# A graph layer on one core: more of the node stream run behind the last edge quad, and gathers of node rows finished earlier

**Profiler page.** How to read it: one execution, slowest core, us unless ns; L and a number is a source line. 1 busy time by engine, 2 the same in 40 slices (tenths; PEclk the granted TensorE clock), 3 DMA queues, 4 the chain that set the end, 5 groups by cost and what they waited for, 6 DMA issues and landing times.

```text
span 1413.3 us, 19159 instructions
## 1 busy us (share of the span) xinstructions
PE 1218.8 (86%) x5619; PEld 831.8 (59%) x5619; DVE 1128.2 (80%) x3437; ACT 942.7 (67%) x1867; POOL 1048.0 (74%) x804
## 2 busy tenths in 40 slices
PE   7878888889888888888888888884599999999993
PEld 2224566666666666666666666663376767666672
DVE  8998999999999999999999999993145545454542
ACT  0005899998999999999998999994243434344340
POOL 8877777777677777777777677754188888888886
PEclk9988999999999999999999999997799999999997
DMA  9999899998999999999998999994578787777765
GB/s 307 363 367 350 267 302 303 307 307 251 301 301 301 304 309 305 300 302 311 302 298 253 304 298 301 301 294 80 165 126 144 130 144 131 144 140 134 143 102 56
DMA packets 168873, 348.04 MB, mean 246 GB/s; under 512 B 20960, under 2 KB 105920, under 8 KB 168768
## 3 DMA queue, kind: packets, MB, share of 16 engines
q1 hardware_dynamic: 96640, 268.78, 55.8%
q0 software_dynamic: 72128, 78.02, 33.3%
HBM read 163.21 MB, written 183.53 MB: 245 GB/s over the span
## 4 chain that ended last, share of the span: by engine, by line
DVE 44%; POOL 23%; issue 15%; DMA 13%; PE 2%; ACT 1%; SPq 0%; DVEq 0%; POOLq 0%; ACTq 0%
POOL out_rows L434 19%; DVE stats L802 11%; DVE hs L978 10%; DMA segment_sums<-row_now,add_idx 9%; DVE stats L809 3%; DVE high_hot L858 3%; DVE edge_a L988 3%; DVE equal L947 3%; DMA xs<-in_x 3%; DVE msg L970 3%; DVE low_hot L857 3%; POOL segment_sums L405 2%; DVE edge_a L983 1%; POOL look_now L395 1%; POOL xg L385 1%
## 5 line engine op out<-in xcount | busy, mean ns | idle before, releaser
L475 ACT ACTIVATE ps_u<-xs,shift,rstd 128x256 f32<-128x256 f32 x784 | 406.4, 564 | 76.8 <-PE ps_u L631 47.6
L405 POOL DMA_INDIRECT segment_sums<-row_now,add_idx x196 | 314.8, 1606 | 143.4 <-DMA segment_sums<-row_now,add_idx 83.1
L434 POOL DMA_INDIRECT out_rows<-xg,out_idx x196 | 317.2, 1618 | 91.0 <-issue 62.7
L802 DVE BATCH_NORM_STATS2 stats<-xs 128x6 f32<-128x256 f32 x784 | 268.7, 409 | 3.7 <-DMA xs<-in_x 3.7
L978 DVE TENSOR_TENSOR hs<-ps_u,xs 128x512 f32<-128x512 f32 x392 | 258.3, 679 | 12.8 <-PE ps_u L636 12.7
L385 POOL DMA_INDIRECT xg<-in_x,dst_i x196 | 216.1, 1103 | 59.6 <-issue 58.0
L395 POOL DMA_INDIRECT look_now<-slot_table,look_idx x196 | 194.1, 990 | 62.1 <-issue 55.5
L636 PE MATMUL ps_u<-lone_parts,all_ones 128*128 128x512 bf16 x392 | 143.4, 386 | 69.0 <-ACT ps_u L475 66.1
L1061 DVE TENSOR_SCALAR edge_a<-edge_a 128x1024 f32<-128x1024 f32 x49 | 35.6, 727 | 195.9 <-ACT edge_a L560 195.9
L664 PE MATMUL ps_f<-wf_s,edge_a 128*128 128x256 f32 x784 | 182.3, 386 | 0.0
L760 PE MATMUL ps_u<-wo_s,edge_b 128*128 128x256 f32 x784 | 179.1, 382 | 2.4 <-DVE xg L1078 2.4
(11 more groups left out here) (131 smaller groups left out, 1919.9 us busy)
## 6 DMA issues: line engine op xcount, KB each, us to landing
xs<-in_x SPq DMA_DIRECT2D x98, 1024.0 KB, 8.3
out_rows<-hs SPq DMA_DIRECT2D x98, 1024.0 KB, 5.3
segment_sums<-zeros SPq DMA_DIRECT2D x5, 5280.0 KB, 48.3
row_now<-segment_sums SPq DMA_DIRECT2D x49, 528.0 KB, 3.8
attr<-in_attr_t SPq DMA_DIRECT2D x49, 128.0 KB
xg<-in_x,dst_i POOLq DMA_INDIRECT x196, 5.7
look_now<-slot_table,look_idx POOLq DMA_INDIRECT x196
segment_sums<-row_now,add_idx POOLq DMA_INDIRECT x196
```

The lines of the kernel that those rows point to most:

```text
L405: pool.indirect_dma_start(sums[:, :], at(add_idx[:, q % RN, j:j + 1]), row_now[:, q % RN, j], None, compute_op=ALU.add).then_inc(added, 16)
L434: pool.indirect_dma_start(out[:, :], at(out_idx[:, q % 4, j:j + 1]), f_out_rows[:, q % 4, j], None, compute_op=ALU.add).then_inc(out_added ...
L475: ins = act.activation(ps_u[:, k, bass.ts(i, F)], xs[:, g % XS, a], ACT.Relu, bias=shift[:, q % 2, c:c + 1], scale=rstd[:, q % 2, c:c + 1])
L802: ins = dve.bn_stats(stats[:, q % 2, h * GA + a], xs[:, g % XS, a])
```

**Starting point.**

- median of 3 runs: 1414.34 us (1408.32 to 1416.67)
- profiled execution: 1415.11 us, span 1413.3 us
- busy in the span: PE 86%, DVE 80%, POOL 74%, ACT 67%
- 500 to 600 us (loop): DVE 99.16 us, ACT 92.77, PE 87.13, POOL 74.97; DMA share 1.00
- 980 to 990 us: POOL 6.21 us, PE, DVE and ACT 0.00; DMA share 0.37
- 1100 to 1200 us (second phase): PE 100.00 us, POOL 83.67, DVE 49.39, ACT 41.37
- chain that ended last: DVE 44%, POOL 23%, issue 15%, DMA 13%

**Computes.**

```python
def ssp(x):
    return softplus(x) - log(2)

hn = maximum(layernorm(x), 0)                    # x: 100000 x 256
Wij = (ssp(edge_attr @ Wf1 + bf1) @ Wf2 + bf2) * edge_weight
m = segment_sum((hn @ W_in)[dst] * Wij, src, num_segments=100000)
m = ssp(m @ Wo1 + bo1) @ Wo2 + bo2
out = x + hn + m
```

**Modification.** 24 quads (LIGHT) now leave out one bank each, where two quads left out a group of four banks each; so 24 banks (six groups) in three rounds follow the last quad, where 8 banks in one round did. Rounds are counted in banks instead of groups, and a group can begin in one round and end in the next. The gathers that GpSimd spreads over the first 44 quads are spread over the first 42.

```diff
-LATE = 2
-ROUNDS = QUADS + LATE // 2
-LIGHT = tuple(QUADS * (2 * i + 1) // (2 * LATE) for i in range(LATE))
+BANKS = GROUPS * 4
+FULL = 8
+LATE = 24
+ROUNDS = QUADS + LATE // FULL
+LIGHT = tuple(2 + (QUADS - 2) * (2 * i + 1) // (2 * LATE) for i in range(LATE))
...
-GATHER_QUADS = QUADS - 5
+GATHER_QUADS = QUADS - 7
...
-        def groups_in(r):
-            return 1 if r in LIGHT else 2
-
-        def first_group(r):
-            return 2 * r - sum(1 for q in LIGHT if q < r)
+        def banks_in(r):
+            return FULL - 1 if r in LIGHT else FULL
+
+        def first_bank(r):
+            return FULL * r - sum(1 for q in LIGHT if q < r)
 
         def has_bank(r, n):
-            return n < 4 * groups_in(r)
+            return n < banks_in(r)
...
             for r in range(ROUNDS):
-                for g in range(first_group(r), first_group(r + 1)):
+                ended = range(first_bank(r) // 4, first_bank(r + 1) // 4)
+                for g in ended:
                     if g == GROUPS - HS:
                         sp.wait_ge(added, 16 * TILES)
...
-            def stream_stats(q, h, half):
-                g = first_group(q) + h
-                dve.wait_ge(x_loaded[g % XS], 16 * (g // XS + 1))
-                for a in range(half * 4, half * 4 + 4):
-                    ins = dve.bn_stats(stats[:, q % 2, h * GA + a], xs[:, g % XS, a])
-                if h == 1 and half == 1:
+            def stream_stats(q, n):
+                bank = first_bank(q) + n
+                g, a = bank // 4, 2 * (bank % 4)
+                if bank % 4 == 0:
+                    dve.wait_ge(x_loaded[g % XS], 16 * (g // XS + 1))
+                for i in range(2):
+                    ins = dve.bn_stats(stats[:, q % 2, 2 * n + i], xs[:, g % XS, a + i])
+                if n == banks_in(q) - 1:
                     ins.then_inc(stats_made, 1)
...
                 if more:
-                    stream_stats(r + 1, 0, 0)
-                    stream_stats(r + 1, 0, 1)
+                    for n in range(4):
+                        stream_stats(r + 1, n)
                 combine(r, 0)
                 combine(r, 1)
...
-                if wide:
-                    stream_stats(r + 1, 1, 0)
-                if has_bank(r, 4):
-                    combine(r, 4)
-                if wide:
-                    stream_stats(r + 1, 1, 1)
                 if more:
+                    stream_stats(r + 1, 4)
+                    stream_stats(r + 1, 5)
+                combine(r, 4)
+                if more:
+                    stream_stats(r + 1, 6)
+                    if has_bank(r + 1, 7):
+                        stream_stats(r + 1, 7)
                     variance_terms(r + 1)
```

More of the change, by code:

```diff
@@ L19 @@
 OVERLAP = GROUPS * GR - ATOMS
-LATE = 2
-ROUNDS = QUADS + LATE // 2
-LIGHT = tuple(QUADS * (2 * i + 1) // (2 * LATE) for i in range(LATE))
+BANKS = GROUPS * 4
[3 more added lines that the diff above has]
+LIGHT = tuple(2 + (QUADS - 2) * (2 * i + 1) // (2 * LATE) for i in range(LATE))
+assert len(set(LIGHT)) == LATE and FULL * ROUNDS == BANKS + LATE
 LOW, HIGH = 256, 392
@@ L266, in by_span @@
             return tile.rearrange("p (s a) f -> p s (a f)", s=SPANS)
-        def groups_in(r):
-            return 1 if r in LIGHT else 2
-        def first_group(r):
-            return 2 * r - sum(1 for q in LIGHT if q < r)
+        def banks_in(r):
+            return FULL - 1 if r in LIGHT else FULL
+        def first_bank(r):
+            return FULL * r - sum(1 for q in LIGHT if q < r)
         def has_bank(r, n):
-            return n < 4 * groups_in(r)
-        assert first_group(ROUNDS) == GROUPS
+            return n < banks_in(r)
         @block.sync
@@ L342, in _ @@
                         load_x(g + XS)
-                    if g == first_group(r) and r + 2 < QUADS:
+                    if g == ended[0] and r + 2 < QUADS:
                         sp.wait_ge(filt1_done, r + 1)
@@ L463, in norm_stream @@
             def norm_stream(q, n):
-                g, k = first_group(q) + n // 4, n % KC
-                part = 4 * g + n % 4
+                bank = first_bank(q) + n
+                g, k = bank // 4, bank % KC
                 if n == 0:
                     act.wait_ge(norm_ready, q + 1)
-                if part < KC:
+                if bank < KC:
                     act.wait_ge(lone_opened, 1)
                 else:
-                    act.wait_ge(part_summed, part - KC + 1)
+                    act.wait_ge(part_summed, bank - KC + 1)
                 for i in range(2):
-                    a = 2 * (n % 4) + i
-                    c = (n // 4) * GA + a
+                    a, c = 2 * (bank % 4) + i, 2 * n + i
                     ins = act.activation(ps_u[:, k, bass.ts(i, F)], xs[:, g % XS, a], ACT.Relu,
@@ L529, in _ @@
                     first_exp(r)
-                if has_bank(r, 4):
-                    norm_stream(r, 4)
+                norm_stream(r, 4)
                 if r < QUADS:
                     copy_edges(r)
-                if has_bank(r, 5):
-                    norm_stream(r, 5)
+                norm_stream(r, 5)
                 if r < QUADS:
                     first_log(r)
-                if has_bank(r, 6):
-                    norm_stream(r, 6)
+                norm_stream(r, 6)
                 if r + 1 < ROUNDS:
@@ L634, in add_lone @@
             def add_lone(q, n):
-                pe.wait_ge(stream_normed, 4 * first_group(q) + n + 1)
-                pe.matmul(ps_u[:, n % KC], all_ones[:, :], flat(lone_parts[:, :, :]), start=False, stop=True,
+                bank = first_bank(q) + n
+                pe.wait_ge(stream_normed, bank + 1)
+                pe.matmul(ps_u[:, bank % KC], all_ones[:, :], flat(lone_parts[:, :, :]), start=False, stop=True,
                           skip_group_check=True).then_inc(lone_added, 1)
@@ L703, in _ @@
                     project(r - 1)
-                if r and has_bank(r - 1, 6):
+                if r:
                     add_lone(r - 1, 6)
@@ L724, in _ @@
                     merge(r - 1, 0)
-                if r < ROUNDS and has_bank(r, 4):
+                if r < ROUNDS:
                     add_lone(r, 4)
@@ L728, in _ @@
                     merge(r - 1, 1)
-                if r < ROUNDS and has_bank(r, 5):
+                if r < ROUNDS:
                     add_lone(r, 5)
@@ L755, in f_mul @@
                 else:
-                    pe.wait_ge(part_summed, 4 * GROUPS)
+                    pe.wait_ge(part_summed, BANKS)
                 rows = ps_u[:, :, :].rearrange("p k (a f) -> p (k a) f", f=F)
@@ L808, in edge_stats @@
                 for j in range(JT):
-                    ins = dve.bn_stats(stats[:, q % 2, 2 * GA + j], xg[:, q % XG, j])
-                if groups_in(q) == 1:
-                    ins.then_inc(stats_made, 1)
+                    dve.bn_stats(stats[:, q % 2, 2 * GA + j], xg[:, q % XG, j])
             def small_done(q, n):
@@ L879, in _ @@
             edge_stats(0)
-            for h in range(2):
-                for half in range(2):
-                    stream_stats(0, h, half)
+            for n in range(banks_in(0)):
+                stream_stats(0, n)
             variance_terms(0)
@@ L973, in combine @@
             def combine(q, n):
-                g, a = first_group(q) + n // 4, 2 * (n % 4)
-                if n % 4 == 0 and g >= HS:
+                bank = first_bank(q) + n
+                g, a = bank // 4, 2 * (bank % 4)
+                if bank % 4 == 0 and g >= HS:
                     dve.wait_ge(out_stored[g % HS], 16 * (g // HS))
-                dve.wait_ge(lone_added, 4 * g + n % 4 + 1)
-                dve.tensor_tensor(flat(hs[:, g % HS, a:a + 2]), ps_u[:, n % KC], flat(xs[:, g % XS, a:a + 2]), ALU.add
+                dve.wait_ge(lone_added, bank + 1)
+                dve.tensor_tensor(flat(hs[:, g % HS, a:a + 2]), ps_u[:, bank % KC], flat(xs[:, g % XS, a:a + 2]), ALU.add
                                   ).then_inc(part_summed, 1)
@@ L993, in _ @@
             for r in range(ROUNDS):
-                more, wide = r + 1 < ROUNDS, r + 1 < ROUNDS and groups_in(r + 1) == 2
+                more = r + 1 < ROUNDS
                 if 1 <= r <= QUADS:
@@ L1009, in _ @@
                     cap_exp(r)
-                if wide:
-                    stream_stats(r + 1, 1, 0)
-                if has_bank(r, 4):
-                    combine(r, 4)
-                if wide:
-                    stream_stats(r + 1, 1, 1)
-                if more:
+                if more:
+                    stream_stats(r + 1, 4)
[5 more added lines that the diff above has]
+                        stream_stats(r + 1, 7)
                     variance_terms(r + 1)
                     variance_square(r + 1)
-                if has_bank(r, 5):
-                    combine(r, 5)
+                combine(r, 5)
                 if more:
@@ L1030, in _ @@
                     norm_2(r + 1)
-                if has_bank(r, 6):
```

(2 more changed lines are left out.)

**After the run.** Slower: a run takes 7.6% more time than it did.

| | before | after |
|---|---|---|
| median | 1411.33 us (4 runs, 1406.47 to 1416.67) | 1519.71 us (4 runs, 1511.24 to 1525.43) |
| ratio, 95% interval | | 1.0762 [1.0691, 1.0833] |
| profiled execution, span | 1413.3 us | 1523.6 us |
| last `hs` add of the streams ends | 974.1 us | 1082.3 us |
| last add into the sums has landed | 998.9 us | 1109.9 us |

A forecast was written before the change was run, and what follows sets the result against it. The prediction took GpSimd's adds into the segment sums, the last landing at 998.9 us, to bound the second phase's start. Terms of -2 + 2, and perhaps -2 from a shorter pause, gave 1412 us, range 1399 to 1423.

The forecast's parts named there:

- the 16 moved banks take 21.5 us off VectorE's path: VectorE's loop: 16 more banks behind the last quad, 1.34 us each, make its edge rows ready about 21.5 us sooner.
- the price: VectorE's busy time per bank, two statistics and one add: 1.34 us.
- the forecast 980: End of the streams: near 980 us, ahead of the adds.
- GpSimd's adds set the end, and rows that come sooner only lengthen their queue: Before the second phase: the last add lands at 998.9 us; GpSimd already runs behind, so about none of 21.5 us comes off.
- the adds' own pace hardly changes: GpSimd in the loop: 17.51 us per quad, with its number of adds, gathers and looks unchanged.
- 2 us for one or two adds that meet the streams: GpSimd's last adds: streams run some 10 us longer beside them, landing takes 5.67 instead of 3.90 us, costing 2 us.
- the earlier gathers cost about 2 us: GpSimd: earlier gathers mostly fill its waits and take an estimated 2 us from its last quads, entered as -2.
- the strongest way to another outcome: GpSimd's loop: fewer stream bytes, adds landing sooner, 0.3 us less per quad, about 13 us, 1400 us; faster had chance 0.29.

**Why the prediction was wrong.**

The forecast was 1412 us, with a range of 1399 to 1423; measured were 1519.7 us.

**The main cause of the 108 us.** The node stream is loaded in groups of four banks, and a round of the loop used to end with a whole group; with single banks left out, 36 of 50 rounds leave the next to begin inside a group. A group's buffer is then freed only by the first banks of the very round whose later statistics need its next content. In one such round the load goes out 5.7 us ahead of the need and VectorE waits 3.63 us; in the kernel before the time from the load's issue to the need was 8.95 us, for a load that lands in 8.3 us (median). In all, 41 loads came late, against 4 before. The waits for x grew from 3.7 to 74.9 us. With a fifth x buffer they vanish and the time falls from 1519.7 to 1463.3 us, while the same buffer gives the kernel before nothing (ratio 1.0041 [0.9997, 1.0085]). With the same 24 banks moved in whole groups, the kernel takes 1426.1 us, so 94 of the 108 us come with the cut by banks. With four buffers and no adds into the sums at all, the waits for x were still 65.0 us and the total 1468.4 us (one run): the adds do not make the loads late.

**The second cause.** With the loads in time, 54 us of loss over the kernel before remain by the medians (1463.3 against 1409.6 us in the same measurement; one of the four runs took 1443.1 us). They sit ahead of the last add into the sums, which lands 50 us later than before. Most of that is the adds' pace: 18.3 us per quad with five buffers, 19.9 us in the changed kernel, 17.5 us before; 12.6 us were lost already before quad 2's first add. A quad's adds go in two half quads, the second only when the first has landed. Half quads that start within 2 us of a group's store and load take 10.4 us in the changed kernel, those that start 2 to 5 us behind it 8.5 us; the changed kernel has 53 of the first kind in 43 quads, the kernel before 9, since its groups and its adds came at an even beat. Storing only half of each group, with five buffers, brought another 29 us (1434.2 us; at least 7.5 us by the nearest runs of the two). So traffic of the streams beside the adds is shown to cost time; that the uneven beat is what makes more adds meet it is read from the traces only and was not changed by itself.

A half quad's adds land in 3.9 us behind the streams and, in the median, in 7.0 us inside the loop of the changed kernel (5.2 us in the kernel before). The Trainium skill, "DMA: Bandwidth & Descriptors", section "Issuing engines are not separate DMA queues", states that transfers started by different engines run on the same 16 DMA engines and interleave; these numbers agree with it.

**Step by step.**

- That the 16 moved banks take 21.5 us off VectorE's path: wrong, and the step that failed first. The step priced a bank by its busy time, 1.34 us, took the loop as bound by VectorE alone, and put the waits for loads at nothing: it never asked when a group's load can start once groups no longer end with rounds. Those waits came to 74.9 us, and the rows of quads 2 to 44 came every 18.60 us instead of 17.08. Even with the loads in time (five buffers), a round with one bank less and the full round beside it take 16.63 + 16.88 us instead of 2 x 17.10, so a bank is worth 0.7 us, not 1.34. With the same banks moved in whole groups, the first two of the three rounds behind the last quad, with little or no edge work to fill their waits, take 16.2 and 15.5 us for 8 banks each, where the price makes 10.7 us; there the last quad's rows came 5.7 us sooner than before and the streams ended 21 us later, at 995 us instead of the forecast 980.
- That GpSimd's adds set the end, and rows that come sooner only lengthen their queue: right. With the banks moved in whole groups the last add landed 5 us later, in spite of the earlier rows, and the adds' lag behind the rows at quad 44 grew from 22.9 to 29.6 us. In the changed kernel the rows came later, and the adds still fell 60 us behind.
- That the adds' own pace hardly changes, with 2 us for one or two adds that meet the streams: wrong. Two landing times of the kernel before, 5.67 us beside the streams and 3.90 us behind them, gave a hint that they get in each other's way; the forecast applied that to two adds at the end and not to all 98 half quads. The adds of quads 2 to 44 took (19.87 - 17.51) x 42 = 99 us longer, of which a part follows from the loop's own slowing. Either miss alone was large: 1463.3 us with the loads in time, 1468.4 us without any adds.
- That the earlier gathers cost about 2 us: an estimate without a row behind it, but too small to matter either way. With them undone, the changed kernel takes 1516.9 us (one run, inside the 1511 to 1525 us of the changed kernel); VectorE then waits 16.7 us for gathered rows, where the changed kernel does not wait for them.
- That the strongest way to another outcome is 1400 us, by adds that land sooner with fewer stream bytes per quad: it did not come. The range up to 1423 us had no mechanism behind its upper end; a loop slowed by its own loads had no place in it.

**What to carry to other kernels.**

When work is cut finer than the buffers it is loaded into, follow one buffer through the loop: the time from the load's issue, right behind the instruction that frees the buffer, to the first instruction that needs it again must exceed the load's landing time, here 8.3 us, in every position that the cut can take. The kernel before had 0.6 us to spare (8.95 us in the round read), and after the change 41 loads came late. And where small dependent transfers (the adds) run beside bursts of large ones, price their pace over the whole loop, not only where the change acts: here they took 17.5 us per quad before, 18.3 to 19.9 us with the stream cut by banks.

**What was not expected of the hardware.**

In the changed kernel an indirect add of 128 rows of 1056 bytes, the second of its half quad, landed in 3.9 us with the streams done and in a median of 7.0 us beside stores and loads of 1 MB each. In the kernel before that median was 5.2 us, although the DMA share over 200 to 900 us fell from 0.99 to 0.88 with the change: a lower mean load of the DMA engines did not mean that adds landed sooner.
